# Routing a mixture of experts batch by batch inside the attention loop, with the shared expert on turned rows

## What was changed

The ordered table gets a fixed region for each expert, of 128 padding rows and 4096 rows (a row now holds the masked input, the token number and the gb row of its batch, 257 floats in place of 129). So a token's place no longer needs the counts of all batches: each batch is routed on its own, and a running place for each expert is moved on. For batches 0 to 5 this (choose, mask, rank, place, four indirect writes) runs inside the attention loop, two batches later; batches 6 and 7 are routed in the epilogue. The padding rows are written by 16 indirect writes during batches 0 and 1, in place of the plain writes of empty rows in batches 1 to 6. An ordered tile ends at its expert's last rows and may reach back over the region's padding or rows that another tile has too. After the last batch a list of tiles is made (an expert and a first row for each), at most 47; PE and SP read it by register for every tile. The ring of loaded rows is 12 deep where it was 4, and the tile loops are unrolled by 12.

The shared expert leaves the tile loop. The turned h2 of a batch (128 channels by 512 tokens) is stored in the loop and loaded again. Per batch it takes four 512-column matmuls with the weights as the stationary operand, which give turned activations, and eight 128-column matmuls down. gb is folded into its down weights. These are placed between the steps of batch 7's own chain, and continue behind it until all eight batches are done; then the 47 ordered tiles start. gb is applied to an ordered tile as it leaves PSUM, so at the end one addition per batch is left, all on DVE.

```diff
...
@@ -34,15 +35,18 @@
 W = 32
 E, F = 16, 256
 TOK = B * T // P
-SORTED = 48
-SLOTS = TOK + SORTED
-ZEROED = SORTED // (B - 2)
+TILES = TOK + E - 1
+RING = 12
+FRONT = P
+REGION = FRONT + B * T
+PADS = 16 * E
 OFF = [i * (i + 1) // 2 * P for i in range(NQ + 1)]
 CAUSAL = OFF[NQ]
 MASKED = -1.0e30
-ROW = C + 1
+ROW = 2 * C + 1
 NOBODY = 1 << 20
 DEEP = 4
+SEQ = (6, 0, 1, 2, 3, 4, 5, 7)
...
-        sorted_d = nc.dram_tensor("sorted_rows", (SORTED * P, ROW), f32, kind="Internal").ap()
+        sorted_d = nc.dram_tensor("sorted_rows", (E * REGION, ROW), f32, kind="Internal").ap()
...
+            def load_gb_rows(b):
+                sp.wait_ge(scattered, b * (NQ * 16) + PADS)
+                sp.sem_inc(sp_waits_passed, 1)
+                sp.dma_start(rows[:, :, C + 1:ROW], mod_d[ds(b, 1), 4 * C:5 * C].unsqueeze(1).to_broadcast([P, NQ, C]))\
+                  .then_inc(gb_rows_loaded, 16)
...
-            def load_shared(t, k):
-                sp.dma_start(row_in[:, k, 0:C], rows_d[ds(t * P, P), :]).then_inc(row_loaded[k], 16)
+            batch(0, False, True, False)
+            batch(1, True, True, False)
+            with sp.Fori(2, B - 1) as b:
+                batch(b, True, True, True)
             def load_sorted(t, k):
-                sp.dma_start(row_in[:, k, :], sorted_d[ds((t - TOK) * P, P), :]).then_inc(row_loaded[k], 16)
+                row = nc.values_load_multi_w_load_instructions(
+                    table[0:1, 1, ds(t, 1)], engines=[mybir.EngineType.SP], min_val=0, max_val=E * REGION - P,
+                    skip_runtime_bounds_check_because="a place in a region of the sorted rows")[1][0]
+                sp.dma_start(row_in[:, k, :], sorted_d[ds(row, P), :]).then_inc(row_loaded[k], 16)
...
-            for n in range(1, TOK // DEEP):
-                for k in range(DEEP):
-                    sp.wait_ge(rowT_copied, (n - 1) * DEEP + k + 1)
-                    load_shared(n * DEEP + k, k)
-                for e in range(3 * (n - 1), min(3 * n, E)):
-                    load_expert(e)
...
-            with sp.Fori(TOK // DEEP, SLOTS // DEEP) as n:
-                for k in range(DEEP):
-                    sp.wait_ge(rowT_copied, (n - 1) * DEEP + k + 1)
-                    load_sorted(n * DEEP + k, k)
-            for k in range(8):
-                sp.wait_ge(row_sent[k], 16 * (SORTED // 8))
+            for e in range(HALF):
+                load_expert(e)
+            load_gb_rows(B - 1)
+            for e in range(HALF, E):
+                load_expert(e)
+            sp.wait_ge(table_ready, 1)
+            sp.wait_ge(scattered, PADS + B * NQ * 16)
+            for k in range(RING):
+                load_sorted(k, k)
+            with sp.Fori(1, TILES // RING) as n:
+                for k in range(RING):
+                    sp.wait_ge(row_sent[k], n * 16)
+                    sp.sem_inc(sp_waits_passed, 1)
+                    load_sorted(n * RING + k, k)
+            for t in range(TILES // RING * RING, TILES):
...
+            def scatter(b):
+                pool.wait_ge(gb_rows_loaded, b * 16 + 16)
+                pool.wait_ge(masked_ready, b + 1)
+                pool.wait_ge(dest_ready, b + 1)
+                pool.sem_inc(pool_waits_passed, 1)
+                for i in range(NQ):
+                    pool.indirect_dma_start(sorted_d, bass.IndirectOffsetOnAxis(ap=dest[:, i:i + 1], axis=0),
+                                            rows[:, i, :], None).then_inc(scattered, 16)
...
+            scale_proj(B - 1)
+            pool.wait_ge(gb_loaded, 16)
+            pool.wait_ge(misc_used, first_job(B - 1) + jobs(True, False, True).index("wdn") + 1)
+            pool.wait_ge(turned_ready, 6 + 3 * 16 * B)
+            fold_gb(range(3))
+            scatter(B - 2)
+            shift_residual(B - 1)
+            fold_gb(range(3, B))
             power(B - 1, var_eps2, rstd2, var2_ready, rstd2_ready)
...
-            for t in range(TOK):
-                if t % NQ == 0:
-                    pool.wait_ge(masked_ready, t // NQ + 1)
-                pool.indirect_dma_start(sorted_d, bass.IndirectOffsetOnAxis(ap=dest[:, t:t + 1], axis=0),
-                                        rows_all[:, t, :], None).then_inc(scattered, 16)
...
+            scatter(B - 1)
+            def send(t, k):
+                pool.wait_ge(out_copied, t + 1)
+                pool.sem_inc(pool_waits_passed, 1)
+                pool.indirect_dma_start(routed_d,
+                                        bass.IndirectOffsetOnAxis(ap=row_in[:, k, C:C + 1].bitcast(i32), axis=0),
+                                        row_out[:, k % DEEP, :], None, bounds_check=B * T - 1,
+                                        oob_is_err=False).then_inc(row_sent[k], 16)
+            with pool.Fori(0, TILES // RING) as n:
...
+            def choose(b, job):
+                def route(ins, n):
+                    ins.then_inc(route_step, 1)
+                    dve.wait_ge(route_step, b * ROUTE_STEPS + n)
+                dve.wait_ge(misc_used, job)
+                V.tensor_reduce(top[:, :], logits[:, :, :], AX.X, ALU.max).then_inc(top_ready, 1)
+                dve.wait_ge(top_ready, b + 1)
+                route(V.tensor_tensor(wide[:, :, :], logits[:, :, :], t_bc(top[:, :]), ALU.is_equal), 1)
+                route(V.tensor_tensor(wide2[:, :, :], wide[:, :, :], e_bc(iota_e1[:, :]), ALU.mult), 2)
+                route(V.tensor_reduce(top_e[:, :], wide2[:, :, :], AX.X, ALU.min), 3)
+                V.tensor_tensor(one_hot[:, 0:NQ, :], e_bc(iota_e1[:, :]), t_bc(top_e[:, :]), ALU.is_equal)\
+                 .then_inc(one_hot_made, 1)
...
+                dve.wait_ge(score_exp, b + 1)
+                route(V.tensor_scalar(score[:, :], score[:, :], 1.0, None, ALU.add), 4)
+                route(V.reciprocal(score[:, :], score[:, :]), 5)
+                dve.wait_ge(scattered, b * (NQ * 16) + PADS)
+                V.tensor_tensor(rows[:, :, 0:C], xr[:, :, :], score[:, :].unsqueeze(2).to_broadcast([P, NQ, C]), ALU.mult)
+                route(V.tensor_scalar(token_col, token_col, float(T), None, ALU.add), 6)
+                dve.sem_inc(masked_ready, 1)
+            def place_tokens(b, job):
+                def route(ins, n):
+                    ins.then_inc(route_step, 1)
+                    dve.wait_ge(route_step, b * ROUTE_STEPS + n)
+                dve.wait_ge(misc_used, job + 1)
+                route(V.tensor_tensor(wide[:, :, :], ranks[:, 0:NQ, :], e_bc(place[:, :]), ALU.add), 7)
+                route(V.tensor_tensor(wide2[:, :, :], wide[:, :, :], one_hot[:, 0:NQ, :], ALU.mult), 8)
+                route(V.tensor_reduce(dest_f[:, :], wide2[:, :, :], AX.X, ALU.add), 9)
+                V.tensor_copy(dest[:, :], dest_f[:, :]).then_inc(dest_ready, 1)
+                V.tensor_tensor(place[:, :], place[:, :], ranks[:, NQ, :], ALU.add).then_inc(place_moved, 1)
+                dve.wait_ge(place_moved, b + 1)
...
+            def sh_mult(n, a):
+                dve.wait_ge(sh_gate_done, 2 * n + a + 1)
+                dve.wait_ge(sh_up_ready, 4 * n + 2 * a + 2)
+                if n >= 2:
+                    dve.wait_ge(sh_down_ready, n - 1)
+                V.tensor_tensor(sh_act[:, n % 2, a, :], sh_gated[:, a, :], (score_bank[1], turned_bank[0])[a][:, :],
+                                ALU.mult).then_inc(sh_act_ready, 1)
+            def sh_add(n):
+                b = SEQ[n]
+                here = x1_all[:, b * NQ:b * NQ + NQ, :]
+                dve.wait_ge(sh_down_ready, n + 1)
+                if n == 0:
+                    dve.wait_ge(x1_loaded, 16)
+                V.tensor_tensor(here, x1[:, :, :] if b == B - 1 else here,
+                                turned_bank[1 + n % 2][:, :].rearrange("p (i c) -> p i c", i=NQ), ALU.add)\
+                 .then_inc(sh_added, 1)
+            def list_tiles():
+                chain(V.tensor_tensor(tiles_of[:, :], place[:, :], region_start[:, :], ALU.subtract))
+                chain(V.tensor_scalar(tiles_of[:, :], tiles_of[:, :], 1.0 / P, (P / 2 - 0.5) / P, ALU.mult, ALU.add))
+                chain(V.tensor_scalar(tiles_of[:, :], tiles_of[:, :], 2.0 ** 23, None, ALU.add))
+                chain(V.tensor_scalar(tiles_of[:, :], tiles_of[:, :], -2.0 ** 23, None, ALU.add))
+                chain(V.tensor_tensor(sq[:, :, :], lower[:, :, :], tiles_of[:, :].unsqueeze(1).to_broadcast([P, E, E]),
+                                      ALU.mult))
+                chain(V.tensor_reduce(first_tile[:, :], sq[:, :, :], AX.X, ALU.add))
+                chain(V.tensor_tensor(end_tile[:, :], first_tile[:, :], tiles_of[:, :], ALU.add))
+                chain(V.tensor_scalar(chosen[:, :], end_tile[:, :], tile_no[:, 0:1], None, ALU.is_le))
+                chain(V.tensor_reduce(tile_cols[:, 0:1], chosen[:, :], AX.X, ALU.add))
+                chain(V.tensor_scalar(chosen[:, :], iota_e[:, :], tile_cols[:, 0:1], None, ALU.is_equal))
```

(189 more changed lines are left out.)

608 lines of the change are left out of this document (292 added, 316 removed).

## The program it belongs to

```python
mod = (silu(c) @ wmod).reshape(8, 6, 1, -1)      # sa, ca, ga, sb, cb, gb
# ga, gb: sign kept, magnitude at least 0.25
h = layernorm(x) * (1 + ca) + sa
x = x + ga * attention(h, ..., FIRE bias, causal)
h = layernorm(x) * (1 + cb) + sb                 # called h2 below
logits = h @ w_router.T                          # 16 experts
mask = one_hot(top_1(logits))
scores = sigmoid(logits) * mask
masked = scores.T[:, :, None] * h[None]
gate, up = split(einsum('eth,ehf->etf', masked, gate_up_proj))   # f = 256
expert_out = einsum('etf,efh->eth', up * silu(gate), down_proj)
shared = silu(h @ w_gate.T) * (h @ w_up.T) @ w_down.T
out = x + gb * (shared + expert_out.sum(0))
```

## The kernel as it stood

| what | us |
|---|---|
| median of 3 runs (722.62 to 723.35) | 723.3 |
| the profiled execution: its own time | 725.17 |
| its span | 723.4 |
| setup and batch 0, until about | 134 |
| batches 1 to 6, each | 56 |
| last head's values matmuls end (chain of waits) | 508.4 |
| batch 7's own chain, until the rank matmuls end | 534.5 |
| tiles 0 to 31 (shared expert), with the 32 indirect writes | 535 to 603 |
| tiles 32 to 79 (ordered table) | 603 to 694 |
| last indirect writes land | 704 |
| routed rows loaded, scaled, added, stored | 704 to 723.4 |

### Its profile

One profiled execution on the slowest core, in us unless ns is written; L12 is line 12 of the kernel. 1 busy time (PEld: TensorE's weight loads), 2 busy tenths in 40 slices (PEclk: granted clock), 3 DMA queues, 4 the chain that ended last, 5 costly groups with the idle time before them and its releaser, 6 DMA issues.

```text
span 723.4 us, 17785 instructions
## 1 busy us (share of the span) xinstructions
PE 610.4 (84%) x5260; PEld 396.5 (55%) x5262; DVE 453.1 (63%) x1896; ACT 408.2 (56%) x815; POOL 260.8 (36%) x321
## 2 busy tenths in 40 slices
PE   1877079999999999999999999999568976999960
PEld 0322046676666666676676766766335654556540
DVE  5888165685676676666767766765349853544536
ACT  4985036776776776777676776767023432434420
POOL 4457202214314316217136135003101771545543
PEclk9999669999999999999999999999679997999995
DMA  2498822433534435416416335421926831222208
GB/s 55 97 201 204 214 76 67 155 109 124 141 111 153 121 89 181 130 53 200 118 63 210 98 105 163 126 72 37 278 56 180 258 99 43 65 61 58 60 17 232
DMA packets 85840, 88.27 MB, mean 122 GB/s; under 512 B 10751, under 2 KB 71553, under 8 KB 85804
## 3 DMA queue, kind: packets, MB, share of 16 engines
q1 hardware_dynamic: 83244, 83.61, 41.2%
q0 software_dynamic: 2560, 4.22, 1.7%
HBM read 51.04 MB, written 27.32 MB: 108 GB/s over the span
## 4 chain that ended last, share of the span: by engine, by line
PE 67%; DVE 12%; POOL 6%; issue 6%; DMA 5%; SPq 2%; ACT 2%; DVEq 0%; POOLq 0%; ACTq 0%
PE turned_bank L1334 22%; PE y_bank L1351 10%; PE score_bank L1318 8%; PE turned_bank L1513 7%; PE turned_bank L1337 6%; POOL sorted_rows L725 4%; DMA bias<-biased 2%; PE misc L1298 2%; DVE probs L1075 2%; PE misc L1286 2%; PE score_bank L1520 1%; PE misc L1528 1%; PE y_bank L1528 1%; PE misc L1377 1%; DMA kf<-feature_terms 1%
## 5 line engine op out<-in xcount | busy, mean ns | idle before, releaser
L993 DVE CUSTOM_DVE_ANT_0 biased<-score_bank,bias 128x512 f32<-128x512 f32 (+3 forms) x512 | 227.8, 486 | 105.8 <-PE score_bank L1318 82.1
L756 ACT ACTIVATE probs<-turned_bank 128x512 f32<-128x512 f32 (+1 forms) x384 | 182.7, 526 | 101.8 <-PE turned_bank L1334 101.6
L1334 PE MATMUL turned_bank<-ident,biased 128*128 128x128 f32 x1280 | 220.9, 285 | 0.2 <-ACT biased L763 0.2
L1334 PEld LDWEIGHTS turned_bank<-ident,biased 128*128 128x128 f32 x1280 | 157.7, 142 | 32.9 <-issue 19.5
L1337 PE MATMUL turned_bank<-neg_ident,rowmax 128*128 128x128 bf16 x768 | 151.9, 221 | 0.0
L763 ACT ACTIVATE biased<-biased,neg_max 128x512 f32<-128x512 f32 x128 | 92.7, 724 | 22.9 <-DVE neg_max L1001 22.5
L1513 PE MATMUL turned_bank<-bias 128*128 (+1 forms) x160 | 88.8, 637 | 10.5 <-issue 6.3
L1318 PE MATMUL score_bank<-kf,qf 48*128 48x512 bf16 (+3 forms) x512 | 72.5, 305 | 25.7 <-DMA kf<-feature_terms 19.9
L1337 PEld LDWEIGHTS turned_bank<-neg_ident,rowmax 128*128 128x128 bf16 x768 | 85.4, 111 | 0.0
L1351 PE MATMUL y_bank<-probs,vaug 128*32 128x512 f32 (+3 forms) x1024 | 82.0, 438 | 0.7 <-ACT probs L756 0.7
L1318 PEld LDWEIGHTS score_bank<-kf,qf 48*128 48x128 bf16 x512 | 27.8, 94 | 82.3 <-issue 42.3
(11 more groups left out here) (184 smaller groups left out, 837.3 us busy)
## 6 DMA issues: line engine op xcount, KB each, us to landing
qf<-feature_terms SPq DMA_DIRECT2D x64, 192.0 KB
kf<-feature_terms SPq DMA_DIRECT2D x64, 192.0 KB
bias<-biased SPq DMA_DIRECT2D x11, 640.0 KB, 5.7
feature_terms<-parts SPq DMA_DIRECT2D x16, 384.0 KB, 4.3
feature_terms<-parts SPq DMA_DIRECT2D x16, 256.0 KB, 4.6
bias<-_L_ffn_gate_up_proj_dram SPq DMA_DIRECT2D x16, 256.0 KB
bias<-later SPq DMA_DIRECT2D x5, 640.0 KB, 6.0
sorted_rows<-empty_row SPq DMA_DIRECT2D x6, 516.0 KB, 6.0
```

Source lines behind the costliest of these rows:

```text
L756: act.activation(probs[:, c0:c0 + n], turned_bank[k][:, 0:n], ACT.Exp).then_inc(turned_free, 1)
L993: last = V.tensor_tensor_reduce(out=biased[:, s, OFF[i]:OFF[i] + n], in0=score_bank[k][:, c0:c0 + n], in1=bias_v[:, head_of(h), OFF[i]:OFF ...
L1334: last = mm(dst, biased[:, s, OFF[i] + j * P:OFF[i] + j * P + P], ident[:, :], is_transpose=True, start=True, stop=(i == NQ - 1))
```

## Expected

TensorE was taken to set the pace to the end of attention, then a row of stages: 570 us to the ordered tiles + 94 tiles + 10 drain + 15 final part = 689; predicted 688 us, range 671 to 706.

## Measured

Change in run time: -6.3%.

The changed kernel takes 675.0 us (median of 4, 674.6 to 681.41) against 723.1 us (median of 4, 722.62 to 723.35): ratio 0.9365, 95% interval 0.9337 to 0.9393. The profiled execution took 674.67 us and spans 672.9 us, 50.5 less than the 723.4 of before.

A forecast was written before the change was run, and what follows sets the result against it.

The forecast's parts named there:

- The direction: Whole kernel: faster by over 0.2% at 0.95, within 0.2% at 0.01, slower at 0.04.
- The sum of this stage: Batch 7's chain and shared expert together, from 512 us, end at 570 us, where before they ended at 603.
- The shared products: Shared expert's matmuls: 512-column products at 0.98 us, two down products at 0.45; 5.7 us of PE a batch, 46 for eight.
- The stalls: Batch 7's chain after attention: stalls add some 4 us, beside some 8 us of PE work.
- The failed step in the loop: Attention loop: rank matmuls and DVE's choosing, masking and placing add 1 us a batch in six batches, +6 us.
- The mis-sized term: the ordered tiles: Ordered expert tiles: 47 at 2.0 us each with a register load before every product, 94 us, ending at 664.
- The drain: Behind the ordered tiles: the drain of 10 us stays.
- The final part: End of the kernel: 19 us loses its multiplications and becomes some 15 us.
- The rival: Register load stalls PE 0.9 us per tile (+35), added DVE chains delay maxima 1 us per batch (+6): 730 us; no separate chance.

## Afterwards

### Why the prediction was right, and where its terms were off

**The direction and the main cause.** The forecast was 688 us, in a range of 671 to 706; measured were 675.0 us against 723.1. The main cause is the stage between the last head of attention and the ordered expert tiles, which shrank from 98.6 to 59.3 us. In it PE's busy time fell from 69.7 to 52.4 us and its idle time from 29 to 7. Three things make up those 39 us; two were tested by a run, the third is what remains:

- The indirect writes no longer stand in one queue at the end. In the kernel before, PE stood without work for 9.6 us until they had landed and the first ordered row was loaded, and with 16 of the 32 writes into the ordered table left out the time fell by 10.7 us. In the changed kernel 24 of the 32 are issued inside the attention loop or batch 7, and the last eight under shared work.
- The shared expert's matmuls fill the waits of batch 7's own chain (projection, norm, router). In the changed kernel, with the shared work of seven batches moved behind that chain, the time rose by 11 us and the ordered tiles started 10.4 us later: the bare chain leaves PE idle for 15.6 of 34.5 us, at a granted clock of 0.70 (0.94 over the whole stage when threaded).
- PE has less to do. The traces show 52.4 us of PE work in the stage instead of 69.7. A batch of the shared expert on turned rows takes 5.2 us (559.86 to 565.08 us in the trace), 42 for eight, and a shared tile in the old form takes 1.64 us where nothing holds it up (read where half of the writes were left out), 52 for 32. The 31 matmuls that ranked all tokens at once (5.4 us) are gone. No run isolated this part; it is what remains of the 39 us, about 17. PE's busy time fell by 17 us too, of which the tiles and the rank matmuls explain 15; the rest is likely the clock, 0.87 before and 0.94 after. The two tested parts come from runs on different kernels, so that the three add up is an estimate.

**The sum of this stage came out (570 us forecast for the start of the ordered tiles, 568.9 measured), and the reasoning held:** PE's work sets the stage, with the tile list and the last writes hidden. Its terms were off in both directions. Forecast were 46 us for the shared expert, 8 for the chain and 4 of stalls, from 512; measured were 42, 10.6 and 7, from 509.6. The shared products were cheaper than forecast (0.86 us instead of 0.98 each, 5.2 us a batch instead of 5.7), because the 0.98 had been read from a product whose weights are addressed by a register. The stalls were larger (PE is busy 52.4 of 59.4 us), and the granted clock was 0.82 in the 10 us with the largest hole and 0.84 in the next 10. A part of that hole comes from the load of batch 7's residual, issued behind 1.8 MB of x1: with the residual issued first it landed after 3.9 us instead of 11.6 and the stage was 2 us shorter. Most of it stayed, since POOL then waited for the gb rows of batch 6 and still issued four writes and folded five sets of weights before batch 7's rstd.

**The failed step in the loop.** The prediction charged 1 us to each of six batches, for the routing that DVE and PE now do inside the loop, +6. The end of attention did move by +5.0 us, but not for that reason. The step failed; the number was luck. From batch 1's V projection to batch 6's it is 256.8 us after and 256.4 before, so five batches of routing cost 0.3 us: DVE had room (busy 36.8 of 56 us before), and the rank matmuls of a batch take 0.23 us in the chain of waits. The 5 us are one wait of PE from 464.8 to 469.8 us, in batch 7. In SP's list the loads of the shared weights, of gb for all batches and five loads of turned rows stand ahead of batch 7's features of heads 4 to 7. With the five loads moved behind the next features, and the routing left in the loop, that wait fell from 5.0 to 1.1 us, attention ended 5.4 us sooner (counted from batch 6's V projection), and the ordered tiles began 3.6 us sooner. No row of before showed a price for SP's order, and the prediction never asked what the new loads would stand in front of.

**The mis-sized term: the ordered tiles.** Forecast were 2.0 us for each of 47 tiles and 10 us of drain, 104 us; measured were 88. Two errors add up:

- From the first product to the last, 47 tiles came every 1.74 us, so 82 us for 47 and 12 us less than forecast. The prediction took the old 1.92 us and added for a register load before every product; it overlooked what the unrolling by 12 gives. With the expert a constant, the stage lasted 81.8 us instead of 88.0: loading and addressing by register cost 0.13 us a tile. With only PE's loop over the ordered tiles written out in the kernel before, its register loads kept, four tiles took 7.2 us instead of 7.7, again 0.13 a tile, and the kernel 717.6 instead of 722.3 us. PE's waits list twelve such gaps in the kernel before, 6.3 us in all; unrolled by 12, three are left, 2.3 us in all.
- The drain was forecast at 10 us and is 6. The 10 us were counted from 694, where two of the 48 tiles of the kernel before were still ahead, and those were in the price of the tiles already. From the start of the last gate-and-up product to the last landed write it was 8.1 us before and 7.9 after; less one tile's time, 6 in both. The drain did stay, as the prediction said; its size was wrong.

**The final part** was forecast at 15 us and took 16.1.

**The rival did not come.** A stall of 0.9 us for every register load, and 1 us more per batch for the added DVE chains, would have given 730 us. PE's idle time before products in the whole stretch of ordered tiles is 2.3 us, in three waits at the heads of the rounds, and the loop's batches are no longer than before.

The load of batch 7's residual took 11.6 us issued behind 1.8 MB of x1, and 3.9 us issued ahead of it. On this the Trainium skill bears. In "DMA: Bandwidth & Descriptors", section "Queues, rings and completion order", it says that the DMAs which one sequencer issues share one row of rings, and that each DMA engine takes the descriptors of a ring in their order. With that rule the two traces agree.

### What to carry to other kernels

When a long dependent chain stands behind the last iteration, look for independent work and put it between the chain's steps on TensorE: here that gave 11 of 48 us. Work that is done once at the end and in one queue (32 indirect writes) is worth spreading over a loop whose bounding engine it does not touch. And with every early load that is added, read the list of the engine that issues it and ask which urgent load now stands behind it: two such orders cost 2 and 4 us here, and one of them hid under a term of the right size. Where a stage's price is a pitch times a count, count its drain from the last item of that count.

### What the runs showed of the hardware that was not expected

- A tile whose weights are found by a register takes PE longer than one with constant addresses, even where PE shows no wait: the pitch of a tile was 1.64 us with a constant (in the shared tiles of the kernel before with half of its writes left out, and in the changed kernel with one expert), 1.70 us with one register load per tile, and 1.76 us in the kernel before, where six registers are loaded for four tiles. No run parts the load of the register from the addressing by it.
- One turn of PE's loop with register loads behind it cost 0.5 us (four tiles took 7.7 us, and 7.2 written out with the same register loads). A turn of the same loop with constant addresses left no gap: the shared tiles of the kernel before keep their 1.64 us over it, and so do the ordered tiles of the changed kernel with one expert. The Trainium skill, "Advanced Engine Details and Errata", section "Control Flow Timing", gives some 51 ns for a branch and 108 ns for one with a comparison; the gap measured here is several times that, and stands only where turn and register loads meet. No run shows why.
- POOL's indirect write of 128 rows of 516 bytes was busy for 0.96 us, but in the queue of 32 they followed each other every 1.27 us. The 47 writes of the ordered tiles, at one per 1.70 us, kept step with PE: the last landed 3.3 us after PE's last matmul.
